# Non-local attention block: ScalarE issues all square transfers of the second query block, two per tick

### What does this kernel compute?

```python
x_theta = conv1x1(x, w1, b1).reshape(B, -1, C_MID)      # 2304 x 128, a plain reshape
x_phi   = conv1x1(x, w2, b2).reshape(B, C_MID, -1)      # 128 x 2304
x_g     = conv1x1(x, w3, b3).reshape(B, -1, C_MID)      # 2304 x 128, a plain reshape
att = softmax(einsum('bnc,bcm->bnm', x_theta, x_phi), axis=-1)
y = einsum('bnm,bmc->bnc', att, x_g).reshape(B, C_MID, H, W)
return x + conv1x1(y, w4, b4)
```

### What does the change do?

The sync engine keeps only the first block's 16 squares. They now stand ahead of the two loads of g at the end of an image's last step. ScalarE issues all 16 squares of the second block, two per tick in ticks 10 to 17.

```diff
-    MOVE_AT = {max(TURN_AT) + 1 + r * QUADS // 2 + i: (r, QUADS // 2 + i) for r in range(QUADS) for i in range(QUADS // 2)}
+    MOVE_AT = {max(TURN_AT) + 1 + i: [divmod(2 * i, QUADS), divmod(2 * i + 1, QUADS)] for i in range(QUADS * QUADS // 2)}
...
-            def move_squares(steps_before, s, q):
+            def move_squares(steps_before, s, q=0):
-                sp.wait_ge(span_turned, MOVED * PARTS * steps_before + (q + 1) * PARTS)
+                sp.wait_ge(span_turned, MOVED * PARTS * steps_before + PARTS)
                 for r in range(QUADS):
-                    for b in range(QUADS if q == 0 else QUADS // 2):
+                    for b in range(QUADS):
...
-            for q in range(MOVED):
-                move_squares(0, 0, q)
+            move_squares(0, 0)
...
+                if has_next(s, last):
+                    move_squares(STEPS * n + s + 1, (s + 1) % STEPS)
                 if s == STEPS - 1 and not last:
                     load_g(n + 1, 0)
                     load_g(n + 1, 1)
-                if has_next(s, last):
-                    for q in range(MOVED):
-                        move_squares(STEPS * n + s + 1, (s + 1) % STEPS, q)
                 load_res(n, s, row)
...
             def move_square(steps_before, s, r, b):
-                if (r, b) == MOVE_AT[min(MOVE_AT)]:
+                if (r, b) == (0, 0):
                     act.wait_ge(span_turned, MOVED * PARTS * (steps_before + 1))
...
-            for r, b in MOVE_AT.values():
-                move_square(0, 0, r, b)
+            for r in range(QUADS):
+                for b in range(QUADS):
+                    move_square(0, 0, r, b)
...
                     if t in MOVE_AT and has_next(s, last):
-                        move_square(g_step + 1, (s + 1) % STEPS, *MOVE_AT[t])
+                        for r, b in MOVE_AT[t]:
+                            move_square(g_step + 1, (s + 1) % STEPS, r, b)
```

More of the change, by code:

```diff
@@ L91, in nonlocal_block @@
     X_AT = (3, 5)
-    MOVE_AT = {max(TURN_AT) + 1 + r * QUADS // 2 + i: (r, QUADS // 2 + i) for r in range(QUADS) for i in range(QUADS // 2)}
+    MOVE_AT = {max(TURN_AT) + 1 + i: [divmod(2 * i, QUADS), divmod(2 * i + 1, QUADS)] for i in range(QUADS * QUADS // 2)}
+    assert max(MOVE_AT) < BLOCKS
     FIRST_PROJ = [(c, part) for c in range(STEPS)
```

### What did one profiled run look like?

The page is one execution under the profiler, slowest core; times in us unless marked ns, Lnnn a source line. Parts: engine busy times, 40 slices in busy tenths (PEclk is TensorE's granted clock), DMA queues, the critical chain, the costliest instruction groups (busy, mean ns, idle before and its releaser), DMA issues.

```text
span 1457.3 us, 23661 instructions
## 1 busy us (share of the span) xinstructions
PE 1317.4 (90%) x7632; PEld 1243.1 (85%) x7632; DVE 1030.5 (71%) x2239; ACT 898.8 (62%) x2024; POOL 875.0 (60%) x691
## 2 busy tenths in 40 slices
PE   7799997999979998799988999889998999988996
PEld 7689987899879998799987999789987899878885
DVE  4766786667856788567776777777686766867782
ACT  3466665657655666466655667566656666656664
POOL 2466556766566655666556666477564765656444
PEclk9899999999999999999999999999999999999998
DMA  4455435553455444554545445444454455444443
GB/s 117 106 141 144 138 99 142 147 162 106 113 152 163 119 121 124 151 148 111 140 128 154 119 128 146 125 135 136 137 151 119 127 144 143 121 124 125 133 111 96
DMA packets 141081, 191.10 MB, mean 131 GB/s; under 512 B 29088, under 2 KB 91808, under 8 KB 140960
## 3 DMA queue, kind: packets, MB, share of 16 engines
q1 hardware_dynamic: 108512, 141.91, 35.9%
q10 hardware_dynamic: 32448, 47.67, 11.1%
HBM read 47.91 MB, written 28.31 MB: 52 GB/s over the span
## 4 chain that ended last, share of the span: by engine, by line
PE 39%; DVE 25%; POOL 13%; SPq 11%; issue 5%; ACT 4%; DMA 2%; ACTq 0%; POOLq 0%; DVEq 0%
SPq L278 11%; DVE quads L787 10%; DVE prob L758 7%; POOL pt_lo L410 7%; PE ps_s L436 6%; PE ps_s L437 6%; PE ps_s L438 6%; PE ps_y L436 4%; PE ps_s L444 4%; PE ps_y L438 4%; PE ps_y L437 4%; DVE pt_lo L780 2%; PE ps_t L559 2%; POOL x_hi L360 2%; POOL x_lo L365 2%
## 5 line engine op out<-in xcount | busy, mean ns | idle before, releaser
L410 POOL TENSOR_TENSOR pt_lo<-prob,pt_hi 128x512 fp32r<-128x512 f32 x432 | 557.0, 1294 | 479.2 <-ACT pt_hi L708 478.6
L758 DVE TENSOR_SCALAR_CACHE_REDUCE prob<-ps_s 128x768 f32<-128x768 f32 x432 | 406.3, 945 | 194.0 <-PE ps_s L438 122.2
L708 ACT ACTIVATE pt_hi<-prob 128x512 fp32r<-128x512 f32 x432 | 272.3, 630 | 237.8 <-DMA prob<-quads 119.2
L436 PE MATMUL ps_y<-pt_hi,g_hi 128*128 128x384 f32 x864 | 334.8, 388 | 83.7 <-POOL pt_lo L410 45.0
L632 ACT ACTIVATE prob<-prob,neg_max 128x768 f32<-128x768 f32 x432 | 404.7, 937 | 9.1 <-DVE neg_max L764 7.0
L704 ACT ACTIVATE pt_hi<-ps_t 128x256 fp32r<-128x256 f32 x432 | 165.5, 383 | 251.1 <-PE ps_t L559 211.0
L436 PE MATMUL ps_s<-phi_hi,th_hi 128*128 128x384 f32 x864 | 303.6, 351 | 16.8 <-DVE prob L758 11.2
L438 PE MATMUL ps_y<-pt_hi,g_lo 128*128 128x384 f32 x864 | 297.5, 344 | 0.0
L437 PE MATMUL ps_y<-pt_lo,g_hi 128*128 128x384 f32 x864 | 296.9, 344 | 0.0
L438 PE MATMUL ps_s<-phi_hi,th_lo 128*128 128x384 f32 x864 | 295.2, 342 | 0.0
L437 PE MATMUL ps_s<-phi_lo,th_hi 128*128 128x384 f32 x864 | 294.8, 341 | 0.0
(11 more groups left out here) (88 smaller groups left out, 1423.0 us busy)
## 6 DMA issues: line engine op xcount, KB each, us to landing
prob<-quads SPq DMA_DIRECT2D x1152, 72.0 KB, 2.1
prob<-quads ACTq DMA_DIRECT2D x384, 72.0 KB, 2.2
xc<-x SPq DMA_DIRECT2D x48, 384.0 KB, 4.7
res<-x SPq DMA_DIRECT2D x48, 384.0 KB, 3.7
out<-res ACTq DMA_DIRECT2D x47, 384.0 KB, 3.6
g_rows<-wf SPq DMA_DIRECT2D x48, 192.0 KB, 4.0
g_lo<-g_rows SPq DMA_DIRECT2D x48, 192.0 KB, 3.5
out<-res ACTq DMA_DIRECT2D x2, 192.0 KB, 1.9
```

Of the source, the lines that this page charges most:

```text
L410: nc.gpsimd.tensor_tensor(ring_moved(pt_lo, k), moved_pair(s, k), ring_moved(pt_hi, k).bitcast(F32), ALU.subtract).then_inc(lo0_ready, 1)
L436: nc.tensor.matmul(dst, w_pair[0], x_pair[0], start=begin, stop=False)
L708: nc.scalar.activation(ring_moved(pt_hi, k), moved_pair(s, k), ACT.Copy).then_inc(hi0_ready, 1)
L758: nc.vector.tensor_scalar(prob[:, s % 2, q, part * 2 * UNIT:(part + 1) * 2 * UNIT].rearrange("p (u c) -> p u c", u=2), ps_s[:, at:at + 2, ...
```

### How fast was the old version?

| what | value |
|---|---|
| median time, 3 runs | 1457.55 us (1456.96 to 1458.84) |
| profiled execution's own time | 1459.05 us |
| its span | 1457.3 us |
| busy: PE, DVE, ACT, POOL | 90%, 71%, 62%, 60% of the span |
| chain that ended last: PE, DVE, POOL, sync queue | 39%, 25%, 13%, 11% |
| squares issued by the sync engine / by ScalarE | 1152 / 384, landing in 2.1 / 2.2 us (medians) |
| L708 waiting for a DMA of `prob` from `quads` | 119.2 us in 33 waits, 8.6 us the longest |

### What happened to the run time?

New time over old: 1.0145, so slower.

The changed kernel takes 1478.96 us (median of 4, 1477.28 to 1483.41), the kernel before 1458.19 us (median of 4). The ratio is 1.0145 with a 95% interval of 1.0119 to 1.0171: 1.45% slower, about 21 us. The profiled execution took 1478.98 us, its span is 1477.2 us against 1457.3. The mean granted clock of TensorE is 0.986 in this trace and 0.982 in the one before.

What follows compares the result with a forecast made beforehand. The prediction took the sync engine's list to bound the kernel in each image's last step. A gain of 12 us at image ends against 6 us lost in steps without projections left 6 us less: 1451.5 us, between 1438 and 1465.

Steps and rivals of the forecast that it cites:

- bound by the sync engine's list: Last step of each image: sync engine issues 24 squares in 16.06 us behind two loads of g; ScalarE's rounding waits 7.75 us.
- The term for the gain: Image ends: ScalarE's rounding at 767.7 instead of 769.35 us, 1.7 us less in each of 7 images, 12 us.
- the landing of ScalarE's last square: Image's last step: ScalarE's sixteen squares from 754.05 us end at 765.6 with exponentials, plus 2.1 us to land: 767.7.
- the term against it: Steps without projections: a second square before the next odd tick's rounding, about 0.6 us more in some 10 steps, 6 us.
- In the steps with projections TensorE sets the pace, and I count nothing there: Steps with projections: TensorE sets the pace, so the extra square before the rounding was counted as no loss.
- The way named to the other side: ScalarE's squares end later, delaying the rounding: 0.4 us in 40 steps, no image-end gain, 1473 us; slower had chance 0.26.

### Why was the prediction wrong?

The main cause: ScalarE works its list in order, and every square (one DMA transfer from `quads` to `prob`) that it issues holds it for about 0.6 us. With 16 instead of 8 a step, the roundings of the current step (ScalarE's copies into `pt_hi`) stand behind the squares of the next, in the later ticks and at the next step's start. GpSimd, VectorE and then TensorE wait for those roundings. With eight copies of a constant a step added on ScalarE's queue instead, the sync engine's work untouched, the kernel took 1.22% more (1477.87 us); the change took 1.45% more (1478.96 against 1458.19 us). With each copy cut from 72 to 4 KB it still took 1.11% more. In a step of the last image where the copies left the squares landing within 0.2 us of their old time, 2.4 of the change's 2.7 us were there. The Trainium skill, in "DMA: Bandwidth & Descriptors", under "Issuing engines are not separate DMA queues", says that issuing from several engines saves only the sequencer's time to initiate a DMA, "which is usually small relative to the DMA itself". Here it is 0.6 of the 2.3 us from a square's issue on ScalarE to its landing, and it is what counts, for it is taken from an engine that has other work on the chain.

Point by point.

- The prediction read the image ends as bound by the sync engine's list, and that held. In an image's last step the sync engine held its squares behind two loads of g and ScalarE's rounding waited 7.75 us. With the order alone changed the kernel took 1435.48 us, 23.6 us less.
- The term for the gain, 1.7 us in each of 7 images, 12 us, came out: the traces have 11.8 us over the seven ends. Part of that is luck. The prediction let the end go by the landing of ScalarE's last square; at five of the seven ends the changed kernel's chain runs through the squares and roundings on ScalarE's list and not through that landing, and single ends range from 3.6 us won to 1.1 lost. And it was no gain of the order: with the split kept and the order undone the ends still won 12.2 us. With the order alone they won 25.4, so the split takes about half of it away.
- The step that failed is the term against it: one more square, 0.6 us, before the rounding of the next odd tick, "in some 10 such steps, 6 us". It charged the first pair of squares and forgot the other seven. The losses came to 32 us. The steps without projections lost 14.4 of them. In the last image such a step grew by 2.7 us (25.15 to 27.84), more than four times the term: counted from ScalarE's first square, the roundings are 0.8 us later at tick 11, 1.6 at ticks 13 to 15 and 3.4 at tick 17, for the ticks after 14 have no exponentials for the issues to hide behind.
- "In the steps with projections TensorE sets the pace, and I count nothing there" failed too. Over seven images those steps lost 14.5 us, 10.4 of them in step 3 to 4 and 4.2 in 1 to 2; only step 2 to 3 kept its 30.47. Why the copies on ScalarE's queue bring back just 0.9 of those 4.2 us is not shown.
- The way named to the other side had the right sign, and at 1473 us lay nearer than the forecast of 1451.5, but its reason was ScalarE's squares ending late. With the sync engine's squares 1.3 us late in every step the kernel took 1470.58 us, only 0.75% more, and the middle steps with projections hardly moved; in the changed kernel the wait for landing squares fell from 119.2 to 55.3 us. The issue ahead of the roundings is what costs most; a late landing can be up to 0.3 us of the 2.7 in a step of the last image, and in four places of the changed kernel's trace the chain does run through a landing of 4.2 to 5.3 us. What those four cost is not separated.

What stays open: how much the first step's squares, all issued after ScalarE's nine exponentials, add. With them put back the kernel took 1.34% more than before (1.07 to 1.61), within the spread of the change itself. At 70 us the changed kernel's trace is 3.2 us behind, but 1.8 of them arise before any square is issued, and the kernel with the split alone, which starts in the same way, is only 0.3 us behind there.

### What carries over to other kernels?

A DMA issued by a computing engine is work of that engine in program order: count its issue time against each instruction behind it, tick by tick, and not only against the one behind the first. Moving issues off a long list pays only if the list that takes them has slack at the places where other engines wait for it, and an engine at 62% busy may have none there. When a change has two parts, ask of each what it is worth alone: here the reordering alone gave 1.6% and the split hid it. And where a trace names no cause for idle time before an instruction, look at what stands ahead of it on the list: here 116.3 us of an old wait went over into such idle time and looked like new loss.

### What did the runs show of the hardware?

The time to issue did not go by bytes: on ScalarE two copies of 4 KB took 1.19 us and two of 72 KB 1.18 us, both with 32 rows. Issuing runs beside an activation that was already handed over, but nothing behind it on the list starts meanwhile: in the changed kernel the rounding at 1391.85 us stands behind a square issued from 1391.19 to 1391.81 and shows 0.91 us of idle time with no semaphore as its cause. The Trainium skill's "Advanced Engine Details and Errata", under "Sequencer Loop", has the sequencer read one instruction after another and push those for the engine into a queue; the trace agrees, with exponentials of 0.93 us running while squares of 0.6 us are issued, and with 0.65 and 0.91 us of idle time at ticks 16 and 17, which have no exponentials.
